# A one-core graph layer: eight edits to the sort of neighbour sums

## The chip, the cores and the metric

The kernel runs on 1 core of one Trainium2 chip. Its metric is the time in microseconds (us) that the core takes for one execution, the median of several runs. Five engines work beside each other and meet at semaphores: PE (TensorE, matmuls into PSUM), DVE (VectorE), ACT (ScalarE), POOL (GpSimd, which also issues indirect DMAs) and SP (SyncE, which issues DMAs).

## The reference, cut to what matters

There are N = 12500 nodes with rows of 128 numbers and E = 412500 edges, sorted by `dst`; `src` is in no order. The stage that the change touches computes the neighbour sums of the first layer:

```
gathered = embeddings[edge_col] * edge_val[:, None]
relevant = jax.ops.segment_sum(gathered, edge_row, num_segments=N_NODES)
...
x = _layernorm(x + _L0_gnn_ref(x, src, dst, edge_weight, L0_gnn_W1, L0_gnn_W2), axis=-1)
x = _layernorm(x + _L1_gnn_ref(x, edge_attr_64, ...), axis=-1)
```

Here `edge_row` is `src` and `edge_col` is `dst`, so rows of x are read in order and must be added up by a key in no order. The second layer is an attention over the same edges; the change leaves it alone.

## The kernel before, in words

The program has five blocks, each ended by all engines together: the preparation (`prepare`, L171), the neighbour sort (`neighbours`, L384), two node stages and the attention. Edges lie in tiles of 128, eight tiles make a group, 101 groups a portion, and there are four portions: 404 groups.

**Preparation.** SP loads the edge lists, VectorE makes marks and relative rows from them (L288 to L317), TensorE turns sources and weights so that an edge stands on a partition. POOL and SP store what later stages read (L223 to L267). VectorE's last instruction is L317.

**First part of the sort (main).** Nodes are in 98 buckets of 128. For each portion VectorE counts the edges of each bucket, one instruction a bucket (`count`, L575), and `plan` (L580) makes bucket starts from the counts on VectorE and TensorE. For portion 0 all 98 counts run ahead of the first group, after VectorE has split the sources into bucket and rest (`hi_col`, `lo_col`, L564 to L569); for the others two counts go into each of 49 groups of the portion before, and `plan_at(q)` (L476) names the group after them. POOL writes zeros into the rounded-up end of every bucket (`pad`, L894, eight indirect DMAs), and ScalarE's queue issues one DMA of 6579 KB with zeros behind the last bucket (`fill_tail`, L852). For portion 0 both stand ahead of the first group; POOL waits for its pads before the first scatter of a portion.

A group then goes through: SP loads eight tiles' windows of x rows (`load_edges`, L502); VectorE makes one-hot masks (`hot_of`, `pick_of`); TensorE expands rows of x to edges (`expand`, L762, L770) and ranks each edge in its bucket (`read`, `settle`); VectorE takes the rank (`position`, L628) and makes row numbers (`rows_of`, L638); ScalarE multiplies by the weight (`drain`, L834); POOL scatters eight tiles of 128 messages into `msg_rows` of the portion (L911). Rows, messages and x windows have two buffers. `rows_of` and `drain` wait once for all eight scatters of the group two before (`scattered`).

**Second part (the pass).** When a portion is whole it is read back in order of buckets, nine tiles a step (`load_back`, L517, 580.5 KB in one DMA). VectorE makes a mask of the nine tiles (`place_of_rows`, L645, L649), TensorE adds them up in three windows of PSUM (`window`, L777 to L789), and VectorE adds each window to `rel_acc` (`keep_window`, L657, L661). `back` and `place` have two buffers. The pass runs LAG = PG + 1 = 102 steps behind the main part (L391): steps 0 to 101 are main alone, 102 to 403 both, and the last 102 the pass alone. Ahead of the first pass step of a portion SP waits until its scatters, pads and fill have landed (`portion_whole`, L541), with later loads behind it in SP's order.

**Order.** Every engine's order is written out by hand in its `body`; `march` (L479) cuts the steps into stretches, runs hooks between them and turns long stretches into loops of two steps. VectorE's step is (L663):

```
if second:
    place_of_rows(c)
    base = load_bases(c, p)
...
```

and then position 0, hot and pick of the next group, position 1 and rows 0, keep_window 0, position 2, pick, keep_window 1, two counts where there are any, position 3 and rows 1, keep_window 2. TensorE's step begins with a load of nine registers (`load_shifts`, L774) and window 0 waits for the mask.

## Time and profile before

| | |
|---|---|
| median of 3 runs | 10278.03 us (10262.82 to 10294.21) |
| profiled execution, its own time | 10279.39 us |
| span of that execution | 10277.8 us |
| busy over the span | PE 71%, DVE 60%, ACT 28%, POOL 65% |
| mean granted clock of TensorE | 0.837 |

The profile has one execution of the program. An instruction's line names engine, source line, operation, and out<-in by the program's names. In square brackets, or behind the last bar, stands the time that the engine was idle before, and whose end released it; "issue" is time in which it waited for nothing that the profile shows. Lines with "SPq" or "ACTq" are DMAs as the engine's queue issues them. Some short matmul records can be missing.

### The profile page before, as it was taken

The numbers are of one execution on the slowest core, as the hardware profiler recorded it, in microseconds if no ns is written. First come the engines' busy times: TensorE is split into PE (matmuls) and PEld (weight loads), VectorE is DVE, ScalarE is ACT, GpSimd is POOL, SyncE is SP. The second block draws the span as 40 slices with busy tenths as digits, with TensorE's granted clock in tenths as the row PEclk, the third lists the DMA queues.
The fourth block names the chain that finished last, engine by engine and source line by source line (L and its number), as shares of the span: only waits on it lengthen the run. The fifth ranks groups of instructions, "written<-read, shape, count | busy, mean of one in ns | idle before, by whom it ended". The sixth has DMA issues, their size and how long they took to land. (4 is left out here: it accounts for less than half of the span.)

```text
span 10277.8 us, 225302 instructions
## 1 busy us (share of the span) xinstructions
PE 7285.3 (71%) x53790; PEld 5940.9 (58%) x53791; DVE 6138.6 (60%) x19338; ACT 2848.9 (28%) x7000; POOL 6716.2 (65%) x6616
## 2 busy tenths in 40 slices
PE   0354556566665666666666688888888888888887
PEld 0343446556564656666555466666666666666665
DVE  6353348655775556556445666666666666666665
ACT  1121222122221222222000244444344444444443
POOL 0576777677776777777100477777777777777771
PEclk5556668777787878778778899999999999999996
DMA  8555456666666666666433577777777777777772
GB/s 100 154 133 159 131 144 183 178 196 180 168 178 185 178 167 184 176 176 179 109 99 108 174 209 208 207 208 208 205 208 207 209 208 209 208 209 206 207 210 68
DMA packets 2425936, 1806.23 MB, mean 176 GB/s; under 512 B 814096, under 2 KB 2167762, under 8 KB 2418930
## 3 DMA queue, kind: packets, MB, share of 16 engines
q1 hardware_dynamic: 1709316, 965.47, 35.8%
q0 software_dynamic: 285632, 699.58, 23.2%
q10 hardware_dynamic: 430895, 140.08, 5.7%
q8 instruction: 40, 0.66, 0.0%
q14 instruction: 53, 0.43, 0.0%
HBM read 1494.68 MB, written 343.52 MB: 179 GB/s over the span
## 5 line engine op out<-in xcount | busy, mean ns | idle before, releaser
L911 POOL DMA_INDIRECT msg_rows<-nb_msg,nb_row x3232 | 3340.9, 1034 | 1317.2 <-issue 981.2
L1508 POOL DMA_INDIRECT kv<-kv_rows,edge_words x3232 | 3253.9, 1007 | 991.4 <-issue 961.4
L745 PE MATMUL rank_ps<-nb_onehot,nb_ones_b 128*128 128x98 bf16 x3232 | 721.2, 246 | 1531.5 <-DVE nb_pos_junk L634 896.5
L745 PEld LDWEIGHTS rank_ps<-nb_onehot,nb_ones_b 128*128 128x128 bf16 x3232 | 362.3, 116 | 1747.4 <-DVE nb_pos_junk L634 1030.4
L789 PE MATMUL win_ps<-nb_place,nb_back 128*128 128x128 f32 x7272 | 1305.4, 329 | 0.0
L789 PEld LDWEIGHTS win_ps<-nb_place,nb_back 128*128 128x128 f32 x7272 | 1292.9, 245 | 11.2
L770 PE MATMUL exp_ps<-nb_x_win,nb_pick 128*128 128x128 f32 x6464 | 1208.7, 349 | 107.6 <-DMA nb_x_win<-in_x 107.6
L770 PEld LDWEIGHTS exp_ps<-nb_x_win,nb_pick 128*128 128x128 f32 x6464 | 1126.2, 262 | 108.9 <-issue 108.8
L843 ACT ACTIVATE nb_msg<-exp_ps,w_col 128x128 f32<-128x128 f32 x3232 | 901.7, 377 | 1028.2 <-PE exp_ps L770 1018.9
L1543 PE MATMUL ring_ps<-pick,q_win 128*128 128x128 f32 x6464 | 972.2, 296 | 220.9 <-DVE pick L1671 193.9
L1906 ACT ACTIVATE acc<-out_ps 128x1022 f32 x808 | 823.9, 1020 | 1079.0 <-DVE acc L1789 668.0
L1543 PEld LDWEIGHTS ring_ps<-pick,q_win 128*128 128x128 f32 x6464 | 820.4, 199 | 461.6 <-DVE pick L1671 218.3
L1608 PE MATMUL out_ps<-put,kv 128*128 128x128 f32 x6464 | 951.9, 291 | 123.0 <-ACT acc L1906 113.6
L1678 DVE TENSOR_TENSOR prod<-ke_ps,q_edge 128x512 f32<-128x512 f32 x808 | 556.8, 689 | 770.0 <-PE ke_ps L1559 504.2
L634 DVE SCALAR_TENSOR_TENSOR nb_pos_junk<-rank_ps,nb_onehot 128x98 f32<-128x98 f32 x3232 | 705.2, 256 | 488.5 <-PE rank_ps L745 471.8
L1608 PEld LDWEIGHTS out_ps<-put,kv 128*128 128x128 f32 x6464 | 797.7, 194 | 267.3 <-ACT acc L1906 214.5
L661 DVE TENSOR_TENSOR rel_acc<-rel_acc,win_ps 128x384 f32 x1212 | 670.2, 553 | 436.7 <-PE win_ps L789 385.2
L838 ACT ACTIVATE nb_msg<-nb_lo_col 128x8 f32 (+1 forms) x404 | 87.5, 217 | 2767.2 <-DMA msg_rows<-nb_msg,nb_row 2673.9
L783 PE MATMUL win_ps<-nb_blank_b 128*128 128x384 bf16 x1212 | 485.0, 400 | 421.8 <-DVE nb_place L649 421.0
L643 DVE CAST nb_row<-nb_pos 128x4 int32<-128x4 f32 x808 | 158.5, 196 | 996.1 <-DMA msg_rows<-nb_msg,nb_row 967.9
L1876 ACT ACTIVATE q_edge<-ring_ps 128x512 f32<-128x512 f32 x808 | 484.2, 599 | 841.7 <-PE ring_ps L1543 824.1
L649 DVE TENSOR_TENSOR nb_place<-iota_n,nb_back 128x1152 f32<-128x1152 f32 x404 | 547.9, 1356 | 192.6 <-DMA nb_back<-msg_rows 183.0
(220 smaller groups left out, 10747.5 us busy)
## 6 DMA issues: line engine op xcount, KB each, us to landing
nb_back<-msg_rows SPq DMA_DIRECT2D x404, 580.5 KB
nb_x_win<-in_x SPq DMA_DIRECT2D x3232, 64.0 KB
q_win<-q_rows SPq DMA_DIRECT2D x3232, 64.0 KB
nb_rel_bc<-rel_x SPq DMA_DIRECT2D x404, 256.0 KB
rel<-rel_flat SPq DMA_DIRECT2D x202, 512.0 KB
attr<-in_edge_attr ACTq DMA_DIRECT2D x804, 128.0 KB
msg_rows<-nb_msg,nb_row POOLq DMA_INDIRECT x3232
kv<-kv_rows,edge_words POOLq DMA_INDIRECT x3232
```

The source lines that it names most:

```text
L634: nc.vector.scalar_tensor_tensor(out=pos_junk[:, i], in0=rank_ps[:, i, :], scalar=1.0, in1=onehot[:, b, j, :], op0=ALU.mult, op1=ALU.mult, ...
L661: nc.vector.tensor_tensor(here, here, win_ps[i], ALU.add).then_inc(kept, 1)
L745: return nc.tensor.matmul(to, lhs, hot_cols, start=False, stop=True, skip_group_check=True)
L770: mm = nc.tensor.matmul(exp_ps[k][:, i, :], pick[:, b, j * P:(j + 1) * P], x_win[:, b, j, :], start=True, stop=True)
L789: mm = nc.tensor.matmul(win_ps[i][:, columns[t]], back[:, b, j, 0:D], place[:, b, j, :], start=False, stop=True, skip_group_check=True)
L843: last = nc.scalar.activation(msg[:, b, j, 0:D], exp_ps[k][:, i, :], ACT.Copy, scale=w_col[:, bass.ds(s.g * G + j, 1)])
L911: pool.indirect_dma_start(out=msg_rows[p], out_offset=bass.IndirectOffsetOnAxis(ap=row[:, b, j:j + 1], axis=0), in_=msg[:, b, j, :], in_of ...
L1508: pool.indirect_dma_start(out=kv[:, 2 * i + u, j, :], out_offset=None, in_=kv_rows, in_offset=bass.IndirectOffsetOnAxis(ap=edge_words[:, i ...
L1543: mm = nc.tensor.matmul(to[:, s, :], q_win[:, u, k % 2 * S + s, :], pick[:, k % 2, s, :], start=True, stop=True)
L1608: nc.tensor.matmul(out_ps[:, 0, columns[s]], msg[:, s, :], put[:, k % 2, s, :], start=(s == 0), stop=True, skip_group_check=True)
L1678: nc.vector.tensor_tensor(prod[:, k % 2], ke_ps[k % 2][:], q_edge[:, k % 2], ALU.mult).then_inc(prod_ready[k], 1)
L1906: nc.scalar.activation(acc[:, :, bass.ds(first + 1, SP - 1)], out_ps[:, :, 1:SP], ACT.Copy).then_inc(out_kept[k], 1)
```

## The change

It does eight things. (1) The split of the sources and the 98 counts of portion 0 move to the end of VectorE's work in the preparation; ScalarE's zeroing of `rel_acc` no longer waits for them. (2) `place_of_rows` of the next pass step stands behind the first `keep_window` of a step, no longer at the start of its own step. (3) The zero fill is issued in eight parts of 102 rows of 8256 bytes, one ahead of each of eight successive groups, for portion 0 at groups 4 to 11, for the others after the pads. (4) LAG is PG + 3. (5) A return is read in three DMAs, each waiting for one window of the step two before. (6) `scattered` has one semaphore for each half group, and `rows_of`, `drain` and the low parts' copy wait half by half. (7) Three semaphores are merged into others. (8) Waits and totals follow these.

```
@@ prepare, VectorE's end
+                hi_wide = flat(w_t[:])[:, 0:T]
+                nc.vector.tensor_scalar(bins[:], iota_n[:, 0:BUCKETS], float(P), None, ALU.mult).then_inc(const_done, 1)
+                nc.vector.tensor_scalar(hi_wide, src_col[:, 0:T], -(P - 1) / 2.0, TO_128, ALU.add, ALU.add
+                                        ).then_inc(const_done, 1)
+                dve.wait_ge(const_done, 5)
+                nc.vector.tensor_scalar(hi_col[:], hi_wide, -TO_128, None, ALU.add).then_inc(const_done, 1)
+                dve.wait_ge(const_done, 6)
+                nc.vector.tensor_tensor(lo_col[:], src_col[:, 0:T], hi_col[:], ALU.subtract)
+                for k in range(BUCKETS):
+                    wait(dve, counted, k - 1)
+                    nc.vector.tensor_scalar(cnt_junk[:, k % 2], hi_col[:, 0:PT], bins[:, k:k + 1], None,
+                                            ALU.is_equal, ALU.add, accum_out=cnt[:, k:k + 1]).then_inc(counted, 1)
@@ neighbours
-    LAG = PG + 1
+    LAG = PG + 3
-        scattered, back_in = ([sem(f"{n}{i}") for i in range(2)] for n in ("scattered", "back_in"))
+        scattered = [[sem(f"scattered{i}{h}") for h in range(2)] for i in range(2)]
+        back_in = [sem(f"back_in{i}") for i in range(2)]
+        def tail_at(q, i):
+            return 4 + i if q == 0 else plan_at(q) + 8 + i
@@ SP
                 def load_back(c, p):
                     b = c.slot
-                    wait(sp, win_done, 3 * (c.g - 1))
-                    sp.dma_start(back[:, b], msg_rows[p][bass.ds((c.g - p * PG) * (PASS * P), PASS * P), :]
-                                 .rearrange("(t p) w -> p t w", p=P)).then_inc(back_in[b], 16)
+                    for i in range(3):
+                        if c.has_from(2):
+                            wait(sp, win_done, 3 * (c.g - 2) + i + 1)
+                        at = (c.g - p * PG) * (PASS * P) + i * (3 * P)
+                        sp.dma_start(back[:, b, 3 * i:3 * i + 3], msg_rows[p][bass.ds(at, 3 * P), :]
+                                     .rearrange("(t p) w -> p t w", p=P)).then_inc(back_in[b], 16)
@@ VectorE
                 def rows_of(s, h):
                     b = s.slot
                     dve.wait_ge(pos_done, s.g * G + 4 * (h + 1))
-                    if h == 0:
-                        wait(dve, scattered[b], (s.uses - 1) * 16 * G)
+                    wait(dve, scattered[b][h], (s.uses - 1) * 64)
@@
                     if second:
-                        place_of_rows(c)
                         base = load_bases(c, p)
@@
                     if second:
                         keep_window(c, 0, base[0])
+                        if not isinstance(s.u, int) or s.lo + s.k < ALL - 1:
+                            place_of_rows(c.plus(1))
@@
-                for k in range(BUCKETS):
-                    count(0, slice(k, k + 1), k % 2, k)
@@ ScalarE
                 def drain(s, k):
                     b = s.slot
-                    if k == 0:
-                        wait(act, scattered[b], (s.uses - 1) * 16 * G)
-                        nc.scalar.activation(msg[:, b, :, D:D + 1],
-                                             lo_col[:, bass.ds(s.g * G, G)].rearrange("p (j a) -> p j a", a=1), ACT.Copy)
+                    wait(act, scattered[b][k], (s.uses - 1) * 64)
+                    nc.scalar.activation(msg[:, b, 4 * k:4 * k + 4, D:D + 1],
+                                         lo_col[:, bass.ds(s.g * G + 4 * k, 4)].rearrange("p (j a) -> p j a", a=1), ACT.Copy)
@@
                         act.dma_start(msg_rows[q][bass.ds(at, TAILS * P), :]
-                                      .rearrange("(t a r) w -> t a (r w)", a=8, r=ROWS16),
-                                      zeros[0:TAILS, :].rearrange("t (a x) -> t a x", a=1)
-                                      .to_broadcast([TAILS, 8, ROWS16 * MW])).then_inc(tail_filled, 16)
+                                      .rearrange("(t a r) w -> t a (r w)", a=8, r=ROWS16)[:, i, :],
+                                      zeros[0:TAILS, :]).then_inc(tail_filled, 16)
@@
-                fill_tail(0)()
-                march(act, [plan_at(q) for q in range(1, PORTIONS)], body,
-                      [(2, store_offsets)] + [(plan_at(q), fill_tail(q)) for q in range(1, PORTIONS)])
+                march(act, [tail_at(q, i) for q in range(PORTIONS) for i in range(8)], body,
+                      [(2, store_offsets)] + [(tail_at(q, i), fill_tail(q, i)) for q in range(PORTIONS) for i in range(8)])
@@ POOL
-                                in_=msg[:, b, j, :], in_offset=None).then_inc(scattered[b], 16)
+                                in_=msg[:, b, j, :], in_offset=None).then_inc(scattered[b][j // 4], 16)
```

## Rows read from the trace of the kernel before

**Rows 1.** Windows by stage; columns: stretch, us, busy us by engine, clock, DMA, GB/s

```profile
317.30:1447.00 1129.70, 570.34 (x3191) 467.35 (x3191) 473.38 (x2290) 235.43 (x896) 807.75 (x816) 0.61 0.50 138
1447.00:4950.00 3503.00, 2273.19 (x16062) 2065.60 (x16061) 2208.15 (x7979) 737.60 (x2722) 2557.66 (x2440) 0.79 0.64 178
4950.00:5563.00 613.00, 392.34 (x2121) 360.81 (x2121) 298.47 (x404) 0.00 (x0) 0.05 (x1) 0.76 0.38 98
```

**Rows 2.** Costliest groups of POOL, 3900 to 4850 us, in the merged stretch

```profile
L911 POOL DMA_INDIRECT msg_rows<-nb_msg,nb_row x685 | 720.5, 1052 | 231.3 <-issue 216.9 <-DVE nb_row L643 11.9 <-ACT nb_msg L843 2.4
```

**Rows 3.** Timeline, 137 to 365 us; columns: start, us, engine, line, operation, idle before

```profile
137.66 1.84 DVE L556 TENSOR_SCALAR nb_bins<-iota_n 128x98 f32<-128x98 f32 x1 [54.60 <-PEq L215]
...
141.01 1.77 DVE L564 TENSOR_SCALAR rel_acc<-src_col 128x3232 f32<-128x3232 f32 x1
...
148.88 1.05 DVE L577 TENSOR_SCALAR_CACHE_REDUCE nb_cnt_junk<-nb_hi_col,nb_bins 128x808 bf16<-128x808 bf16 x1
...
247.87 1.03 POOL L898 DMA_INDIRECT msg_rows<-nb_zeros,nb_pad_row  x1 [107.28 <-DVE nb_pad_row L598]
...
317.27 0.99 POOL L911 DMA_INDIRECT msg_rows<-nb_msg,nb_row  x1 [57.25 <-DMA msg_rows<-nb_zeros,nb_pad_row]
...
341.85 0.96 POOL L911 DMA_INDIRECT msg_rows<-nb_msg,nb_row  x1 [4.63 <-DVE nb_row L643]
...
364.19 0.96 POOL L911 DMA_INDIRECT msg_rows<-nb_msg,nb_row  x1 [12.54 <-ACT nb_msg L843]
```

**Rows 4.** Costliest groups of DVE up to 250 us: the counts of portion 0

```profile
L577 DVE TENSOR_SCALAR_CACHE_REDUCE nb_cnt_junk<-nb_hi_col,nb_bins 128x808 bf16<-128x808 bf16 x98 | 95.6, 1051 | 0.0
```

**Rows 5.** DMA queues, 247 to 317 us: packets, MB, share of 16 engines

```profile
q0 software_dynamic: 1024, 6.47, 31.9%
```

**Rows 6.** Waits of POOL around the fills of portions 1 to 3: total, times, longest

```profile
POOL msg_rows L911 <- DVE nb_row L643: 37.3, 5, 36.1
...
POOL msg_rows L911 <- ACT nb_msg L843: 50.1, 4, 33.0
...
POOL msg_rows L911 <- ACT nb_msg L843: 58.8, 3, 45.8
```

**Rows 7.** DMA queues, 846 to 927 us, a fill: q10 ScalarE's, q1 SP's

```profile
q10 hardware_dynamic: 821, 6.74, 26.0%
...
q1 hardware_dynamic: 3000, 1.82, 8.2%
```

**Rows 8.** Waits of POOL, 2600 to 2660 us, at a change of portion

```profile
POOL msg_rows L911 <- DVE nb_row L643: 7.3, 3, 6.7
```

**Rows 9.** Timeline of a merged step with counts, 2798 to 2814 us

```profile
2798.72 0.55 DVE L661 TENSOR_TENSOR rel_acc<-rel_acc,win_ps 128x384 f32 x1
...
2801.08 1.06 PE L770 MATMUL exp_ps<-nb_x_win,nb_pick 128*128 128x128 f32 x8
...
2808.44 0.40 SPq L520 DMA_DIRECT2D nb_back<-msg_rows  x1
...
2810.91 0.56 DVE L661 TENSOR_TENSOR rel_acc<-rel_acc,win_ps 128x384 f32 x1
...
2812.33 1.06 PE L770 MATMUL exp_ps<-nb_x_win,nb_pick 128*128 128x128 f32 x8
```

**Rows 10.** Timeline, 4950 to 4957 us: a return and the mask that waits for it

```profile
4951.77 1.08 SPq L520 DMA_DIRECT2D nb_back<-msg_rows  x2
4956.08 1.36 DVE L649 TENSOR_TENSOR nb_place<-iota_n,nb_back 128x1152 f32<-128x1152 f32 x1 [14.04 <-DMA nb_back<-msg_rows]
```

**Rows 11.** Costliest groups, 4956 to 5563 us, windows alone

```profile
L789 PE MATMUL win_ps<-nb_place,nb_back 128*128 128x128 f32 x1818 | 358.8, 353 | 0.0
...
L783 PE MATMUL win_ps<-nb_blank_b 128*128 128x384 bf16 x303 | 128.2, 423 | 228.9 <-DVE nb_place L649 228.9
```

**Rows 12.** Timeline of TensorE: first matmul behind its register loads, two merged steps

```profile
2795.29 0.21 PE L745 MATMUL rank_ps<-nb_onehot,nb_ones_b 128*128 128x98 bf16 x1 [0.96 <-issue]
...
4203.40 0.26 PE L745 MATMUL rank_ps<-nb_onehot,nb_ones_b 128*128 128x98 bf16 x1 [0.29 <-issue]
```

More of the change, by code:

```diff
@@ L163, in build_gnn @@
             w_col = sb("w_col", [P, TP])
+            hi_col = sb("hi_col", [P, T], BF16)
+            lo_col = sb("lo_col", [P, T])
+            bins = sb("bins", [P, BUCKETS])
+            cnt = sb("cnt", [P, BUCKETS])
+            cnt_junk = sb("cnt_junk", [P, 2, PT], BF16)
+            counted = mid.enter_context(nc.semaphore("counted"))
             prepare(nc, locals())
@@ L317, in _ @@
                 nc.vector.tensor_copy(src_t[:].rearrange("p c e -> p (c e)"), src_col[:]).then_inc(vec, 1)
+                counted = e["counted"]
+                T, PT, BUCKETS = e["T"], e["PT"], e["BUCKETS"]
+                hi_col, lo_col, bins, cnt, cnt_junk = e["hi_col"], e["lo_col"], e["bins"], e["cnt"], e["cnt_junk"]
+                hi_wide = flat(w_t[:])[:, 0:T]
[10 more added lines that the diff above has]
+                                            ALU.is_equal, ALU.add, accum_out=cnt[:, k:k + 1]).then_inc(counted, 1)
             @block.tensor
@@ L365, in uses, with has_from @@
         return self.u + ((self.lo + self.k) // 2 + 1)
+    def has_from(self, n):
+        return not isinstance(self.u, int) or self.lo + self.k >= n
     def has(self, at):
@@ L390, in neighbours @@
     rel_acc, passed = e["rel_acc"], e["passed"]
-    LAG = PG + 1
+    hi_col, lo_col, bins, cnt, cnt_junk = e["hi_col"], e["lo_col"], e["bins"], e["cnt"], e["cnt_junk"]
+    LAG = PG + 3
     PTP = PG * PASS
@@ L416, in neighbours @@
         off_q = sb("off_q", [TP // 32, 8, 4], I32)
-        hi_col = sb("hi_col", [P, T], BF16)
-        lo_col = sb("lo_col", [P, T])
-        bins = sb("bins", [P, BUCKETS])
         bins_b = sb("bins_b", [P, BUCKETS], BF16)
@@ L488, in scattered_by @@
         def scattered_by(p, parity):
-            return sum(1 for g in range((p + 1) * PG) if g % 2 == parity) * 16 * G
+            return sum(1 for g in range((p + 1) * PG) if g % 2 == parity) * 16 * 4
         with nc.Block() as block:
@@ L543, in act_on @@
                         for b in range(2):
-                            sp.wait_ge(scattered[b], scattered_by(p, b))
+                            for h in range(2):
+                                sp.wait_ge(scattered[b][h], scattered_by(p, b))
                         sp.wait_ge(padded, 128 * (p + 1))
-                        sp.wait_ge(tail_filled, 16 * (p + 1))
+                        sp.wait_ge(tail_filled, 128 * (p + 1))
                     return act_on
@@ L555, in _ @@
                 bases = [dve.alloc_register(f"window_start{i}") for i in range(3)]
-                nc.vector.tensor_scalar(bins[:], iota_n[:, 0:BUCKETS], float(P), None, ALU.mult).then_inc(consts, 1)
                 nc.vector.tensor_scalar(bins_b[:], iota_n[:, 0:BUCKETS], float(P), None, ALU.mult).then_inc(consts, 1)
@@ L702, in offsets, with first_place @@
                 def offsets():
-                    dve.wait_ge(firsts_in, 16)
+                    dve.wait_ge(marks_placed, 32)
                     nc.vector.tensor_tensor(off_q[:], first_q[:], first_q[:, :, 0:1].to_broadcast([TP // 32, 8, 4]),
-                                            ALU.subtract).then_inc(offs_ready, 1)
+                                            ALU.subtract).then_inc(consts, 1)
                 def plan_hook(q):
                     return lambda: plan(q)
-                for k in range(BUCKETS):
-                    count(0, slice(k, k + 1), k % 2, k)
+                def first_place():
+                    dve.wait_ge(msg_ready, 2)
+                    place_of_rows(Turn(0, 0, 0))
                 plan(0)
@@ L723, in _ @@
                 shifts = [pe.alloc_register(f"row_shift{t}") for t in range(PASS)]
-                pe.wait_ge(consts, 13)
+                pe.wait_ge(consts, CONSTS)
                 def plan(q):
@@ L923, in _ @@
                 for b in range(2):
-                    pool.wait_ge(scattered[b], scattered_by(PORTIONS - 1, b))
+                    for h in range(2):
+                        pool.wait_ge(scattered[b][h], scattered_by(PORTIONS - 1, b))
 def tables_hook(eng, tables, p):
```

36 lines of the change are left out of this document (14 added, 22 removed).

## The prediction

> **What bounds the kernel now.** I first read the windows by stage. The neighbour sort holds three stretches with different limits: scatters alone (317 to 1447 us), scatters merged with the windows of the portion before (1447 to 4950) and windows alone (4950 to 5563) [rows 1]. Then the costliest groups of POOL. In the merged stretch POOL spends 720.5 us on 685 indirect scatters in 950 us and is idle 231.3 us, of which 216.9 us is "issue", the fixed 0.3 us ahead of each one [rows 2]. So POOL's descriptor work sets the pace: 950 / 685 x 8 = 11.1 us a group of eight. A change can gain only where POOL is stopped, or where it has nothing to do. I therefore read the chain up to its first scatter, POOL's waits, and the windows-only stretch. Shorter waits of ScalarE or VectorE inside the merged stretch gain nothing, as long as POOL stays fed.
>
> **First counts in the preparation.** VectorE is done with the preparation at about 83.1 us and is idle 54.6 us until the block ends [rows 3]. The 98 counts take 95.6 us [rows 4], and they begin only afterwards, at 148.88 [rows 3]. After the change VectorE goes on at 83.1. The wide rounding, its subtraction and the low part cost about 7.1 us (in the old place they start at 141.01 [rows 3], two short conversions follow, and the first count comes at 148.88), the bins 0.2, the counts 95.6: it ends at 186.1. The block now ends with VectorE, not with the stores, at about 186.6. What stays ahead of the plan is 11.2 us in the old order (137.7 to 148.9) less the 7.3 moved: 3.9 us. From the end of the counts to the first pad is 3.4 us (244.5 to 247.87). First pad: 186.6 + 3.9 + 3.4 = 193.9 instead of 247.9, **-54 us**. So 54 of the 96 us of counts are hidden behind the stores, and the rest is still on the path.
>
> **The first zero fill leaves the start.** POOL waits 57.25 us for its eight pads, until 317.27 [rows 3]; in that time the 6.6 MB fill from ScalarE's queue runs beside them. Afterwards the pads are issued until 206. Their landing is bounded by 4.3 us (a return of 580 KB [rows 10]) and the old 57. POOL's queue, mostly pads, took 31.9% of 16 engines over 70 us [rows 5], 22 us of all engines; the copy of the marks, until now hidden behind the counts, runs beside it. 22 us and part of that copy give a first scatter at about 222: 317 - 222 = **-95 us** with the 54 above (bounds -54 and -107). The waits of 4.63 and 12.54 us ahead of the third and fourth group [rows 3], while the fill drains, go too: **-16**.
>
> **Fills of the other portions.** Each one stops POOL once for long: 36.1, then 50.1 and 58.8 us in all [rows 6], 145 us; with small ones around it I take 147. The fill moves 26.0% of 16 engines x 81 us = 21 us of all engines, 2.6 us for each part. In eight parts, one ahead of each group's drain on ScalarE (28% busy over the span, so the issues are hidden there), it can slow a group only by what the engines cannot take. Evenly spread: 64% of 11.1 us [rows 1] is 7.1, and 7.1 + 2.6 = 9.7 us stay below 11.1, so nothing is lost. The other end is that eight parts stop POOL as long as the whole did, 147. While the fill runs, the loads' queue falls to 8.2% [rows 7] and starves, though the engines have room on average: the load is uneven, and the even end too good. But a part holds a queue for an eighth of the time, and loads go out a group ahead. I take about a quarter of the whole's cost, 40. **-147 + 40 = -107.** The first fill now runs in groups 4 to 11, 8 us by the same quarter with fewer loads beside it, and the storing of offsets loses its cover, some 5: **+13** (bounds 0 and 49, a third of the 147).
>
> The Trainium skill (page "DMA: Bandwidth & Descriptors", section on why a DMA increments its semaphore by 16) states that a DMA runs on the largest number of engines up to 16 that divides the slowest dimension of its patterns. By that rule a fill whose slowest dimension is 102 rows runs on six engines, before and after: 7.0 us of each of these for a part, 14.1 in a merged group of 11.1, and 5.2 + 7.0 = 12.2 in an unmerged one of 10.5, an estimate of 62 us instead of 40, so a sum 22 us higher. The trace agrees as far as it goes: 26.0% of 16 engines [rows 7] are 4.2 engines' full time, less than six.
>
> **Returns two groups later.** At a change of portion the SP queue waits for the whole portion's scatters and holds the next group's loads behind it; POOL then waits 7.3 us [rows 8], and 7.6 at the next change. With two groups more in between these scatters have landed. Two changes give 14.9 less about 2 of fixed gaps, the first taken alike: **-18** (bounds -25 and 0). Two groups pass from the merged stretch to the others, near nothing.
>
> **Placing masks a step ahead, merged stretch.** place_of_rows(c+1) now stands in VectorE's queue behind the first keep_window of c, ahead of two positions, a pick, two windows and in some groups two counts; TensorE's settle and POOL's rows wait for these. Its return must be there a good half step earlier. In a group with counts the second expand ends at 2802.14 and the return is issued at 2808.44 [rows 9], behind eight row loads on SP; landing 4.3 us later [rows 10], at 2812.7. The first keep of that step ends at 2811.47: a wait of 1.3 us that is not there today. From a first keep's end (2799.27) to the next step's last expand (2813.39) are 14.1 us; in them VectorE waits for TensorE, and I estimate that TensorE, running on during the new wait, saves 1.2 of these. The loop of two steps is then 12.9 + 10.6 = 23.5 us, or 11.7 a group against 11.1 now. Bounds: nothing, and twice that wait, 2.6 us a group. I take 0.5 x 96 groups with counts = **+48**. In the other 200 merged groups the two counts (2.0 us) are missing from the loop, 21.5 / 2 = 10.7, below POOL's 11.1: 0. SP's two more issues a group (0.4 us each) lie in its waits for expands; ScalarE's second copy of low parts (0.2 us) in its idle time. Half-group semaphores free rows and messages earlier, but POOL, not its suppliers, sets the pace: 0.
>
> **Windows alone.** From 4956 to 5563, 101 groups take 6.0 us each. TensorE is busy 392 us [rows 1], 3.9 each; it stands 228.9 us [rows 11] waiting for the mask, 16 of it at the start, 2.1 a group. Masks a step ahead take that wait away. Late next: TensorE's own register loads between groups (a pause of 0.96 us, or 0.29 where matmuls were queued ahead [rows 12]), and the return's 4.3 us, which two slots cover at 4.8 us a group. VectorE needs 298 / 101 = 3.0 us. I take a pause of 0.9: 101 x 4.8 = 483 instead of 607, **-124** (bounds 0 and -212).
>
> **Sum.** -95 - 16 - 107 + 13 - 18 + 48 - 124 = -299. Against the profiled execution's own 10279.4 us (span 10277.8): about 9980. That run stands 1.4 us above the median of the runs shown, so nothing is corrected.
>
> **Rivals.** *Parts as costly as the whole (0.14).* Parts follow each other at 10.5 us; the whole took the 81 us of rows 7's window, 10 us for an eighth. If a part holds the loads as the whole did, the 147 us stay and the first fill brings some 35 instead of 13 into the run: 9980 + 107 + 22 = 10110. For it: the 8.2% of the loads' queue; against: loads go out a group ahead, and only one part is in flight. (The rule of the Trainium skill quoted above speaks for it too.) *The windows gain nothing (0.12).* The loads of registers at each group and loop end take the place of the mask: 9980 + 124 = 10100. For it: pauses under "issue" on TensorE [rows 12]; against: 0.29 where work is queued. *The mask's wait rules the merged stretch (0.08), slower.* If the return lands some 3 us later than the 4.3 of a quiet queue (it is behind eight row loads and now in three pieces), the loop is 26 to 27 us with counts, 24.5 without: 13.3 and 12.3 a group against 11.1. Price 96 x 2.2 + 200 x 1.2 = 450 us instead of 48: 10380. It turns the sign when the mean merged group passes 12.3 us (299 + 48 + 31 over 300 groups = 1.26 more). Against it: POOL is never short there today. *The parts cancel (0.03):* two of these together, some 10270. The forecast case keeps 0.63.
>
> **How the numbers follow.** 0.3%, 31 us, is about what a measurement of this kernel can tell from no change. The forecast's own bounds give 9860 to 10080; the next two cases reach 10140; above lies 0.11 or so, below a few per cent. Range 9850 to 10140. Faster: 0.63 + 0.14 + 0.12 less a little for two misses at once, 0.87; same 0.05; slower 0.08.
>
> **What would show it.** First scatter near 222 us and no wait of over 20 us on POOL around a fill; the merged stretch at 11.1 us a group, 11.6 with counts, with VectorE's mask waiting for the return; windows alone at 4.8 us a group and no wait for the mask. It is wrong if POOL's idle time in the merged stretch grows beyond "issue", if loads still starve beside the parts, or if the windows stay at 6.0 us.

## The result, and the profile after

The changed kernel takes 10135.22 us (median of 4 runs, 10132.55 to 10152.6) against 10275.7 us for the kernel before beside it: a ratio of 0.9866, 95% interval 0.9847 to 0.9884. It is faster by 1.3%, some 140 us, where the forecast had 299. The profiled run has a span of 10133.6 us, 144.2 below that of before. First the same three stretches as in [rows 1]; the last one is cut to where every group is alone (columns: stretch, us, busy us of PE, PEld, DVE, ACT, POOL, clock, DMA share, GB/s):

```profile
229.00:1323.00 1094.00, 558.81 (x3269) 469.32 (x3267) 482.70 (x2350) 266.06 (x1014) 815.93 (x817) 0.64 0.55 152
1323.00:5016.00 3693.00, 2323.48 (x16013) 2100.04 (x16012) 2185.61 (x7943) 750.39 (x3015) 2543.34 (x2438) 0.77 0.62 169
5040.00:5400.00 360.00, 241.95 (x1912) 222.95 (x1911) 258.88 (x365) 0.00 (x0) 0.00 (x0) 1.00 0.59 150
```

The stretch of scatters alone starts 88 us earlier and is 36 us shorter. The merged stretch has become 190 us **longer** (3693 against 3503 us), and in the windows alone the granted clock is 1.00 (2.4 GHz). The merged stretch is where the forecast gain was lost. The waits from 3900 to 4850 us show it (cut):

```profile
...
DVE nb_place L671 <- DMA nb_back<-msg_rows: 190.5, 45, 6.5
...
DVE nb_pos_junk L657 <- PE rank_ps L770: 170.9, 140, 2.9
...
POOL msg_rows L933 <- ACT nb_msg L867: 57.0, 24, 3.4
POOL msg_rows L933 <- DVE nb_row L665: 29.9, 63, 1.8
```

The mask (L671) waits 190.5 us for its return; before, POOL waited for no engine beyond its fixed gap [rows 2], and now it stands 57.0 us for messages and part of 29.9 us for rows (the fixed gaps are in both numbers). In the same 950 us it issues 652 scatters instead of 685. The row of before held something that the forecast read past: its 216.9 us of "issue" [rows 2] are not all the fixed 0.3 us, but hold six stops of 3.2 to 4.6 us between the first and the second scatter of a group, one every 14 groups. The first of them (timeline of POOL before):

```profile
3961.53 0.96 POOL L911 DMA_INDIRECT msg_rows<-nb_msg,nb_row  x1 [4.14 <-issue]
```

Without them a group there took 10.85 us, not 11.1; what causes them no row shows. One step of the changed kernel shows how the wait reaches POOL (timeline of VectorE, a merged group with counts; columns as in [rows 3]):

```profile
2794.69 0.56 DVE L683 TENSOR_TENSOR rel_acc<-rel_acc,win_ps 128x384 f32 x1
2797.30 1.36 DVE L671 TENSOR_TENSOR nb_place<-iota_n,nb_back 128x1152 f32<-128x1152 f32 x1 [2.06 <-DMA nb_back<-msg_rows]
...
2802.49 0.55 DVE L683 TENSOR_TENSOR rel_acc<-rel_acc,win_ps 128x384 f32 x1
2805.80 0.26 DVE L657 SCALAR_TENSOR_TENSOR nb_pos_junk<-rank_ps,nb_onehot 128x98 f32<-128x98 f32 x1 [2.75 <-PE rank_ps L770]
```

After the first keep VectorE stands 2.06 us for the return. At the next step's start it stands 2.75 us for TensorE's rank: the mask, which used to be made there, is no longer in that gap. Both stops lie on one chain with the positions, the picks and the expansion, and SP issues the next return only after that expansion. Groups take 12.53 us with counts (groups 207 to 250) and 11.70 without (310 to 395), against 11.07 and 11.11 before.

In the windows alone the step worked better than forecast (costliest groups of TensorE, 5040 to 5400 us; compare [rows 11]):

```profile
L814 PE MATMUL win_ps<-nb_place,nb_back 128*128 128x128 f32 x1639 | 226.9, 275 | 0.0
L808 PE MATMUL win_ps<-nb_blank_b 128*128 128x384 bf16 x273 | 89.7, 329 | 118.1 <-DVE rel_acc L683 76.4 <-DVE nb_place L671 41.6
```

A window's matmul takes 275 ns instead of 353, at a clock of 1.00 instead of 0.76, and a group 3.95 us instead of 6.02. What TensorE waits for now is VectorE's keep (76.4 us), the mask only for 41.6.

The start, POOL's timeline:

```profile
195.92 1.03 POOL L920 DMA_INDIRECT msg_rows<-nb_zeros,nb_pad_row  x1 [4.24 <-DVE nb_pad_row L621]
...
228.90 0.99 POOL L933 DMA_INDIRECT msg_rows<-nb_msg,nb_row  x1 [20.84 <-DMA msg_rows<-nb_zeros,nb_pad_row]
```

The first pad stands at 195.9 (forecast 193.9) and the first scatter at 228.9 (forecast 222). But POOL stops again for the next groups (6.20 us ahead of the second, 9.74 ahead of the fourth): the first twelve take 153.6 us, against 140.5 before, where I had expected 137.

### The profile page after: what moved, and what is told of

It is laid out like the page before. It is cut to its first block and busy times, and to the rows that moved or that the text cites. A ratio compares the mean times of both kernels' runs of the same rounds, so it can differ in the third digit from the quotient of the medians.

```text
span 10133.6 us, 229290 instructions
## 1 busy us (share of the span) xinstructions
PE 7223.7 (71%) x53790; PEld 5895.2 (58%) x53791; DVE 6114.5 (60%) x19338; ACT 2890.6 (29%) x7404; POOL 6704.0 (66%) x6616
## 5 line engine op out<-in xcount | busy, mean ns | idle before, releaser
L867 ACT ACTIVATE nb_msg<-exp_ps,w_col 128x128 f32<-128x128 f32 x3232 | 923.7, 369 | 3049.8 <-PE exp_ps L795 3031.7
L814 PE MATMUL win_ps<-nb_place,nb_back 128*128 128x128 f32 x7272 | 1233.3, 316 | 0.0
L814 PEld LDWEIGHTS win_ps<-nb_place,nb_back 128*128 128x128 f32 x7272 | 1221.7, 233 | 5.2
L671 DVE TENSOR_TENSOR nb_place<-iota_n,nb_back 128x1152 f32<-128x1152 f32 x404 | 547.9, 1356 | 606.8 <-DMA nb_back<-msg_rows 605.4
L1793 DVE TENSOR_TENSOR put<-iota_n,put_words 128x512 f32<-128x512 f32 x808 | 564.0, 698 | 132.4 <-issue 132.4
L1766 DVE TENSOR_TENSOR kv<-kv,weight 128x512 f32<-128x512 f32 x808 | 556.2, 688 | 77.5 <-ACT weight L1911 76.6
L1578 PE MATMUL ke_ps<-ident,kv 128*128 128x128 f32 x3232 | 459.2, 288 | 177.0 <-DMA kv<-kv_rows,edge_words 176.5
```

What stands on the lines that cost most here:

```text
L814: mm = nc.tensor.matmul(win_ps[i][:, columns[t]], back[:, b, j, 0:D], place[:, b, j, :], start=False, stop=True, skip_group_check=True)
L867: last = nc.scalar.activation(msg[:, b, j, 0:D], exp_ps[k][:, i, :], ACT.Copy, scale=w_col[:, bass.ds(s.g * G + j, 1)])
L1793: nc.vector.tensor_tensor(put[:, k % 2], iota_n[:].rearrange("p (a e) -> p a e", a=1).to_broadcast([P, S, P]), put_words[:, c.slot, 0, k * ...
```

## The experiments

Fifteen kernels ran, in four sets (1 to 4, 5 to 8, 9 to 12, 13 to 15); a ratio is to the kernel before as it ran beside the set, and the brackets hold its 95% interval. "Group" numbers are mean times between the first scatters of neighbouring groups, from the one trace of each run. How far two such traces differ by themselves shows in run 15: its code behind the start is that of run 2, and from group 101 to the last it takes 3344.8 us against 3331.8, 13 us more.

**1. The masks back at their step's start, everywhere.**

```
 def body(s, lo):            # VectorE
     if second:
+        place_of_rows(c)
         base = load_bases(c, p)
...
         keep_window(c, 0, base[0])
-        if not isinstance(s.u, int) or s.lo + s.k < ALL - 1:
-            place_of_rows(c.plus(1))
...
```

> The changed kernel with the mask again made at the start of its own step, in the merged stretch and in the windows alone; all else as changed. The changed kernel's merged group takes 12.5 us with counts and 11.5 to 12.0 without, against 11.0 to 11.2 before; I put this, some 270 us over 300 groups, on the mask's new place. Theory A (the mask, a step ahead, waits for its return and everything behind it on VectorE waits too) and theory B (the mask no longer fills the time in which TensorE loads its registers at the start of a step) both say: merged groups back to 11.0 to 11.2 us, windows alone back from 4.3 to about 6.0 us a group, so 10135 - 270 + 175 = about 10040. Rival C (something else slows the merged stretch: returns in three pieces, half-group semaphores, parts of the fills): merged groups stay at 11.5 to 12.5 and only the windows' gain is lost, 10135 + 175 = about 10310.

10001.7 us, ratio 0.9752 [0.9736, 0.9769]: faster than the change itself. Merged groups take 10.89 us with counts (206 to 253) and 10.67 without (307 to 403), the windows alone 6.00. So rival C falls: it is the masks alone that slow the merged stretch. From group 101 to the last one it takes 3335.4 us here and 3684.5 in the changed kernel: placing masks ahead costs **349 us** there and gives 206 back in the windows. The other edits, which the forecast had at about -102 in this stretch (84 of the 107 for two of the three fills, and the returns' 18), give 157 against before (3492.8).

**2. Masks ahead in the windows alone.**

```
 def body(s, lo):
     if second:
+        if main:
+            place_of_rows(c)
         base = load_bases(c, p)
...
-        if not isinstance(s.u, int) or s.lo + s.k < ALL - 1:
+        if not main and (not isinstance(s.u, int) or s.lo + s.k < ALL - 1):
             place_of_rows(c.plus(1))
...
-    [(LAG, first_place)]
+    [(LAG, first_place), (NG, lambda: place_of_rows(Turn(NG - LAG, 0, 0)))]
```

(`first_place` keeps only its wait.)

> The changed kernel with the mask at the start of its own step while groups are still scattered, and a step ahead only in the windows alone (the first such step makes its own mask too). Theories A and B: merged groups back to 11.0 to 11.2 us, windows alone stay at 4.3 us: 10135 - 270 = about 9865, faster than both kernels. Rival C: no change, about 10135.

9797.93 us, 0.9549 [0.9533, 0.9565]: both halves came as expected in kind (10.65 to 10.94 us a merged group and 3.95 in the windows), and the time 67 us lower than expected. The two gains add up, and this kernel is the base of the runs below. In its POOL row from 3700 to 4600 us the stops are gone again; none of these waits is longer than 0.3 us:

```profile
L934 POOL DMA_INDIRECT msg_rows<-nb_msg,nb_row x677 | 694.0, 1025 | 206.5 <-issue 168.9 <-DVE nb_row L665 34.5 <-ACT nb_msg L868 3.0
```

**3. Returns ahead of loads.** In SP's body `load_back` stands before `load_edges`; the masks stay a step ahead.

```
 def body(s, lo):            # SP
+    if has_pass(lo):
+        load_back(s.plus(-LAG), (lo - LAG) // PG)
     if lo < NG:
         load_edges(s)
...
-    if has_pass(lo):
-        load_back(s.plus(-LAG), (lo - LAG) // PG)
```

> The changed kernel, mask a step ahead everywhere, but SP issues a group's return ahead of the loads of that step instead of behind them. The return then goes out some 4 to 5 us earlier, more than the 1.2 to 2.3 us for which VectorE waits for it. Theory A: the mask's wait vanishes and merged groups fall to 11.1 to 11.4 us, so about 9890. Theory B: the mask's wait vanishes, VectorE then waits as much longer for TensorE's ranks, and merged groups stay near 12 us, about 10135. A loss is possible where the loads, now behind the return's own wait for windows, come too late.

9952.41 us, 0.9697 [0.9681, 0.9713]. Now the return lies ready 5 us before the mask, which does not wait at all; half of the loss is back (merged 3501 us), but groups stay at 11.3 us. And POOL never stands longer than its fixed gap here. Its row from 3800 to 4700 us, then one group's timeline (POOL, and VectorE's mask beside it):

```profile
L933 POOL DMA_INDIRECT msg_rows<-nb_msg,nb_row x637 | 707.7, 1111 | 194.2 <-issue 189.4 <-ACT nb_msg L867 3.4 <-DVE nb_row L665 1.5
```

```profile
4203.99 0.96 POOL L933 DMA_INDIRECT msg_rows<-nb_msg,nb_row  x1 [0.30 <-issue]
...
4205.03 1.35 DVE L671 TENSOR_TENSOR nb_place<-iota_n,nb_back 128x1152 f32<-128x1152 f32 x1
...
4205.26 2.00 POOL L933 DMA_INDIRECT msg_rows<-nb_msg,nb_row  x1 [0.30 <-issue]
```

Neither theory had this: one scatter takes 2.00 us instead of 0.96, just while VectorE makes the mask. In this run the seventh scatter of a group meets the mask nearly every time (mean 1.87 us). Of the 680 scatters of groups 310 to 394, the 85 with over 0.6 us of a mask beside them took 1.57 to 1.93 us on average (by amount of overlap), the 547 without any 1.01. In groups 310 to 394 the eight scatters of a group take 8.89 us, against 8.23 in run 1, and a group 11.33 against 10.67: the scatters are the whole difference. In the kernel before it was the same, 1.73 us at 0.9 to 1.3 us of overlap against 0.99, but only 42 scatters met so much of a mask; most masks fell partly into POOL's 0.3 us gaps or over two scatters. The Trainium skill (page "SBUF — State Buffer", section "SBUF: two separate sides") says that a VectorE instruction with two SBUF inputs and a GpSimd instruction that reads SBUF share one port pair under an exclusive lock. The trace agrees in kind, with 1.0 us added to a scatter by a mask of 1.35; that it is this lock no run shows by itself.

**4. Masks without a return.**

```
 def place_of_rows(c):
-    dve.wait_ge(back_in[b], c.uses * 48)
...
-        back[:, b, :, D:D + 1].to_broadcast([P, PASS, P]), ALU.is_equal
+        lo_col[:, 0:PASS].rearrange("p (a e) -> p a e", e=1).to_broadcast([P, PASS, P]), ALU.is_equal
...
 def window(c, i):
     if i == 0:
         pe.wait_ge(placed, c.g + 1)
+        pe.wait_ge(back_in[b], c.uses * 48)
```

> The changed kernel with masks made from a constant column instead of the bucket keys that come back with the returned rows, so that VectorE needs no return for them; TensorE waits for the return instead, ahead of the first window of the step. What it leaves out: the windows sum rows by constant keys, so the neighbour sums are not those of the reference; all the work is done in the same amounts. Theory A: with VectorE's wait for the return gone, merged groups fall to 11.1 to 11.4 us, about 9890. Theory B: they stay near 12 us, about 10135, as the mask stands in the second half of the step as before.

9882.96 us, 0.9629 [0.9613, 0.9645], as theory A had it. Merged stretch 3414.5 us: of the 349 us, **270 are the wait for the return**, 79 remain. POOL's row from 3700 to 4600 us:

```profile
L934 POOL DMA_INDIRECT msg_rows<-nb_msg,nb_row x653 | 702.6, 1076 | 199.2 <-issue 180.3 <-DVE nb_row L665 12.5 <-ACT nb_msg L868 6.4
```

In groups 310 to 394 POOL's gaps are 0.30 to 0.32 us everywhere and its eight scatters take 8.62 us instead of the 8.20 of run 2: what remains in groups without counts is again scatters beside the mask.

**5. A fill part on more engines.**

```
-.rearrange("(t a r) w -> t a (r w)", a=8, r=ROWS16)[:, i, :], zeros[0:TAILS, :])
+n = TAILS * P // ROWS16 // 16        # 51
+lo, hi = min(7 * i, n), min(7 * i + 7, n)
+.rearrange("(t a r) w -> t a (r w)", t=16, r=ROWS16)[:, lo:hi, :],
+ zeros[0:16, :].rearrange("t (a x) -> t a x", a=1).to_broadcast([16, hi - lo, ROWS16 * MW]))
```

> The kernel with masks ahead in the windows alone (9798 us), and each zero fill cut another way: the 816 chunks of 16 rows lie as 16 blocks of 51, and a part takes 7 chunks (the last part 2) of every block, so that the slowest dimension of a part is 16 instead of 102. In the kernel it is built on, groups beside a part of the fill take 12.4 (groups 4 to 12), 10.7 (56 to 66), 13.1 (158 to 168) and 14.5 us (260 to 269) against 10.5 and 10.8 elsewhere: some 16 + 2 + 23 + 33 = 74 us. Theory by the rule on engines (the Trainium skill, page DMA: Bandwidth & Descriptors, section on why a DMA increments its semaphore by 16): a part that runs on 16 engines instead of 6 is no longer the longest transfer of a group, most of the 74 us go: about 9740. Rival: the parts cost what they cost by their bytes and by the order of transfers behind them, whatever the shape: no change, 9798.

9896.61 us, 0.9633 [0.9617, 0.9649]: **slower** by 0.9% than run 2; groups 4 to 12, 56 to 66, 158 to 168 and 260 to 269 take 15.0, 13.3, 16.3 and 16.2 us. The DMA queues beside one part, first run 2 (3170 to 3180 us), then this one (3208 to 3218):

```profile
q10 hardware_dynamic: 108, 0.84, 25.1%
q1 hardware_dynamic: 1070, 0.49, 18.1%
```

```profile
q10 hardware_dynamic: 125, 0.92, 91.7%
...
q1 hardware_dynamic: 98, 0.05, 1.6%
```

The part does spread (91.7% of 16 engines instead of 25.1%), as the rule of the Trainium skill on a DMA's slowest dimension says (page "DMA: Bandwidth & Descriptors", section on why a DMA increments its semaphore by 16). But it moves no more: 0.92 MB in 10 us against 0.84, its pieces take 1.25 us each instead of 0.38 (means over all parts), and the loads' queue falls from 0.49 MB to 0.05. Of these two shapes the one on fewer engines was the better: it left the others to the loads. Whether the pieces are slow because more engines run or because the zeros now come from 16 partitions instead of 102 was not tried.

**6. Fills of portions 1 to 3 whole again** (one DMA each at the first part's place):

```
+if q > 0:
+    act.dma_start(msg_rows[q][bass.ds(at, TAILS * P), :].rearrange("(t a r) w -> t a (r w)", a=8, r=ROWS16),
+                  zeros[0:TAILS, :].rearrange("t (a x) -> t a x", a=1).to_broadcast([TAILS, 8, ROWS16 * MW]))
...
+    return
```

> The kernel with masks ahead in the windows alone (9798 us), with the fills of portions 1 to 3 again in one DMA each, issued at the place of their first part; the first fill stays in eight parts. My step was -107 for the spreading: about 9905. By the rows of before and of the kernel it is built on (18.3 against 11.9 us over six groups, and 18.6 against 12.2 over seven, 14.5 against 12.1 over six, less the 58 us that the parts cost) it is nearer +40 to +90. Rival (parts as costly as the whole): no change, 9798.

9859.63 us, 0.959 [0.9574, 0.9606]: 42 us above run 2 by the ratios, 62 by the medians. POOL's one wait of 55.7 us at the last fill is back, where the parts stop it six times for 36.8 in all. The parts are cheaper than the whole, by about half of what I had. (The two traces lie 103 us apart, but they are the fastest execution of run 2 and the slowest of this one.)

**7, 8, 9. One return of 580 KB; whole-group semaphores; returns one group later instead of three.** Each on run 2: `load_back` with one DMA behind the last window of two groups earlier; `rows_of` and `drain` wait for both halves; `LAG = PG + 1`.

> The kernel with masks ahead in the windows alone (9798 us), with each group's rows returned by one DMA of 580 KB, as before, instead of three of a third. With the masks put back, merged groups take 10.7 us instead of the 11.1 of before, which my prediction did not have: something in the change other than the masks gives 0.45 us a group, 130 us in all. Theory R (three returns): merged groups go back to 11.1 us, about 9930. Rival S (half-group semaphores): no change in the merged stretch, 10.7 us, about 9798. In the windows alone one return waits for the last window of two groups earlier instead of the first: up to 1 us a group more, 100 us, under either.

> The kernel with masks ahead in the windows alone (9798 us), with VectorE's rows and ScalarE's messages of both halves waiting for all eight scatters of the group two before, as the kernel before did, instead of each half for its own four. Theory S (half-group semaphores give the 0.45 us a merged group that the prediction did not have): merged groups go back to 11.1 us, about 9930. Rival R (three returns): no change, 9798. The prediction put this edit at 0, on the ground that POOL and not its suppliers sets the pace.

> The kernel with masks ahead in the windows alone (9798 us), with returns one group behind the portion's end instead of three, as before. The prediction put the two groups at -18 (stops of POOL at the changes of portion): then about 9816. Rival: the two groups also give the part of the merged stretch's gain that neither returns in thirds nor half-group semaphores explain (0.2 to 0.4 us a group): about 9880.

One return: 9835.7 us, 0.9566 [0.9546, 0.9585]. Merged groups stay (10.78 to 10.96 us), so theory R falls; the windows alone go from 3.95 to 4.52 us, 58 us. Whole-group semaphores: 9824.98, 0.9562 [0.9546, 0.9578]; merged groups without counts 10.93 instead of 10.65, all merged groups 36 us together, so theory S, which had 130 us, falls too. `LAG` back: 9851.09, 0.9574 [0.9552, 0.9596]; merged stretch 52 us longer. Of these 19 stand at the changes of portion (groups 100 to 106, 200 to 206 and 303 to 307 take 12.3, 12.2 and 11.8 us for 10.9, 10.9 and 11.0), about the 18 that were forecast; most of the rest stands in groups beside the fills, where run 15 differs from run 2 as well. By the intervals none of the three is clear of run 2; by the traces they are worth 58, 36 and 52 us, with some 13 us of doubt in each.

**10. The mask in nine pieces** (merged steps only, on run 2):

```
+for t in range(PASS):
+    last = nc.vector.tensor_scalar(place[:, b, t], iota_n[:], back[:, b, t, D:D + 1], None, ALU.is_equal)
```

> The kernel with masks ahead in the windows alone (9798 us), with the mask of a merged step made by nine comparisons of one column block each (one operand of 128 columns and a scalar per partition) instead of one comparison of two operands of 1152. In the two kernels that only took away VectorE's wait for the return, POOL no longer stood still, yet merged groups took 11.1 and 11.3 us against 10.7 with the mask at the step's start: single scatters took up to 2 us instead of 0.96. Theory D: a scatter that POOL writes while VectorE makes the mask is lengthened by it, because both operands of the mask come from the same memory side as POOL's; nine comparisons with one operand don't do that, and a merged group falls by some 0.3 us, about 9700 (if the nine take up to 2 us together, VectorE still has time: 8.1 of 10.7 us busy). Rival: the scatters are lengthened by something else that stands at that place of the step, merged groups stay at 10.65, or get longer because VectorE has more to do: 9798 or above.

9770.58 us, 0.95 [0.9478, 0.9522]. In groups 310 to 394 the eight scatters take 8.02 us instead of 8.20, a group 10.46 instead of 10.64; with counts nothing changes (10.90). The 134 scatters with over 0.6 us of a mask beside them take 0.98 us, the 489 without any 1.01: the nine comparisons do not lengthen a scatter. The ratio lies 50 us below that of run 2, which stands in another set; by the traces the merged stretch is 24 us shorter than in run 2 and 37 shorter than in run 15. POOL's row from 3700 to 4600 us, to read against that of run 2:

```profile
L942 POOL DMA_INDIRECT msg_rows<-nb_msg,nb_row x690 | 690.8, 1001 | 210.2 <-issue 178.3 <-DVE nb_row L665 28.3 <-ACT nb_msg L876 3.7
```

**11, 12. Smaller pieces; sixteen parts.** A part in pieces of 2 KB (a broadcast of a quarter of the zeros); a fill in sixteen parts with pieces of 4 KB.

> The kernel with masks ahead in the windows alone (9798 us), with each part of a fill written in pieces of 2 KB instead of 8 KB, on the same engines in the same order. In the kernel it is built on a part keeps 4 to 5 engines busy for 8 to 10 us with pieces of 0.38 us each; in the one with parts of 16 blocks 13 to 14.5 engines for the same 10 us with pieces of 1.25 us, loads beside it fell from 35 to 90 GB/s to 7 to 37, and groups beside a part took 2 to 3 us more. Theory Q: a load's pieces wait behind the fill's on the same engine, so shorter pieces let them through sooner: of the 74 us that groups beside parts cost, half or more goes, about 9750. Rival W: the part takes the path to memory for as long as its bytes need, whatever the size of the pieces: no change, 9798.

> The kernel with masks ahead in the windows alone (9798 us), with each fill in sixteen parts of half the size (pieces of 4 KB), one ahead of each of sixteen groups. If a part costs a group what it takes beyond the room in that group, half the bytes per group leave it below the room: of the 74 us nearly all goes, about 9735. If each part costs by its bytes, no change in all: 9798.

9777.93 us, 0.9504 [0.9483, 0.9525], and 9812.14 us, 0.9526 [0.9496, 0.9555]. In the traces groups beside parts cost some 65 us with small pieces, against 74, and sixteen parts stop POOL ten times for 33.2 us at the last fill instead of six times for 36.8. Inconclusive for the pieces, a miss for the sixteen parts, which in all cost no less than eight, as a cost by their bytes would have it.

**13. Masks ahead, no return, nine pieces** (run 4 with the comparisons of run 10 everywhere).

> The changed kernel with masks a step ahead everywhere and no wait for a return (made from a constant column, TensorE waits for the return, as in the run that did so with the one comparison: 9883 us, merged groups 11.07 us without counts), and each mask made by nine comparisons of one operand. What it leaves out: the windows sum rows by constant keys, so the neighbour sums are not those of the reference; the amounts of work are the same. Theory D (what is left of the loss once the return's wait is gone is scatters lengthened by the two-operand mask): merged groups fall from 11.07 to 10.5 us, about 9780. Theory B (it is TensorE's register load without cover): merged groups stay at 11.0 or above, 9880 or more.

9890.11 us, 0.9641 [0.9626, 0.9656]: the time is theory B's, but the groups give two answers. Merged groups without counts fall from 11.06 to 10.47 us, as theory D had it: there the rest of the loss was the two-operand mask beside the scatters. Groups with counts rise from 11.18 to 11.79, and POOL stands for messages (2600 to 3050 us):

```profile
POOL msg_rows L933 <- ACT nb_msg L867: 44.7, 19, 3.2
```

With the same nine pieces at the step's start (run 10) such a group takes 10.90. So where VectorE is fullest, the place costs 0.9 us with nine pieces even without any return to wait for. That fits theory B; that it is TensorE's register load, and not only the longer mask ahead of the positions, was not separated. In the windows alone the nine pieces (one mask then takes 1.85 us instead of 1.35, from its first start to its last end) make a group 4.45 us.

**14. The findings together**: run 2 with nine-piece masks in the merged stretch and 2 KB pieces.

> Masks at their step's start with nine comparisons in the merged stretch, a step ahead with one comparison in the windows alone, fills in eight parts of 2 KB pieces. If the gains of the single runs add up (-28 and -20 by medians, -50 and -46 by ratios to the kernel before): 9700 to 9750; if they were noise of the fills' places: 9770 to 9800. The whole change with its one mis-placed mask moved back.

9750.3 us (5 runs), 0.9501 [0.9488, 0.9514], 5.0% below the kernel before and clear of run 2's interval. But runs 10 and 11 stand at the same ratio by themselves: by ratios their gains do not add. By medians the time lies at the edge of the adding case (9750), which settles nothing, as the sets differ.

**15. The first counts back behind the preparation** (on run 2).

```
-for k in range(BUCKETS):     # prepare
-    wait(dve, counted, k - 1)
-    nc.vector.tensor_scalar(cnt_junk[:, k % 2], hi_col[:, 0:PT], ...).then_inc(counted, 1)
...
+for k in range(BUCKETS):     # neighbours
+    count(0, slice(k, k + 1), k % 2, k)
```

> The kernel with masks ahead in the windows alone (9798 us, first scatter at 226 us), with the first counts again behind the preparation's block. The prediction put the counts at -54 of the -95 us of the start: first scatter at 280, about 9852. Rival: the start is set by the pads and the marks' copy, which now run beside something else, and the counts' place gives less than half: 9825 or below.

9801.59 us, 0.9555 [0.954, 0.957]: no difference to run 2. The first scatter comes at 270.2 instead of 225.9, but group 101 at 1333.7 against 1323.1: 34 of the 44 us are won back by then, 30 of them in the first twelve groups, which take 10.3 us each here. What TensorE waits for tells why: first run 2 from 225 to 390 us, then this run from 270 to 430:

```profile
PE exp_ps L796 <- DMA nb_x_win<-in_x: 73.4, 6, 19.3
```

```profile
PE exp_ps L794 <- DMA nb_x_win<-in_x: 28.1, 3, 23.8
```

The copies of the marks and the stores of offsets, which the counts used to hide, run into the first groups' loads once the counts are out of the way: in this run SP issues the 16 copies of 208 KB at 149 to 160 us and ScalarE's queue the two offset stores of 1664 KB at 257 to 262, all ahead of the first scatter. In run 2 the copies go out at 219 to 232 us, about the first scatter at 226, with the next windows of x behind them in SP's queue (from 238.8), and the stores at 246 to 248. The gain was given back a few groups later.

## Why the prediction went wrong where it did

The direction held, and the time fell just inside the range (9850 to 10140); the size of the gain did not hold. That the range held is luck: large misses of opposite sign met in it. By the traces the time up to group 101 changed by -124.5 us (forecast about -121: -95 - 16 + 13, and -23 for the fill of portion 1, 36 less a third of 40), the merged stretch by +192 (about -54) and what lies behind it by -211 (-124). By the prediction's own steps:

- **Masks a step ahead, merged stretch: the step that failed.** Forecast +48; measured +349 (run 1 against the change). The mechanism was the one I wrote down, a wait for the return inside a loop of two steps, but the loop was sized too short and the yardstick was wrong. (Means over each stretch, from the trace of the changed kernel.) Return leg, from the last expand to the landing: 10.6 us forecast, 11.1 with counts and 11.4 without in the trace. From the landing to the mask: nothing forecast, 0.5 and 0.6 measured. From the mask to the last expand of the next step: 12.9 us with counts (10.9 without) forecast, 13.5 (11.4) measured, since TensorE saved only about half of the 1.2 us that I let it save; it had also lost the mask that covered its pause. Loops of 25.1 and 23.4 us instead of 23.5 and 21.5. And the 10.7 us a group that I set against POOL's 11.1 for 200 groups was no cover: the other edits had brought POOL to 10.7 to 10.9, so each tenth of the loop counted. Nor was 11.1 POOL's own work even before, as I read [rows 2]: without the stops shown above it was 10.85. My third rival named this (450 us at 13.3 and 12.3 us a group); the mean merged group is 12.2 (stops at fills included), just under the 12.3 from which I let the sign turn. I gave it 0.08 because "POOL is never short there today", which says nothing of a loop that the change itself closes.
- **Windows alone.** -124 forecast, -206 measured. The wait went as said; I kept TensorE at 3.9 us a group, but with shorter pauses (118.1 us in 360, longest 1.7, instead of 228.9 in 607) it was granted 1.00 (2.4 GHz) instead of a mean of 0.76 (between 1.2 and 2.4 GHz) and needs 2.7 (241.95 us in 360 us of 3.95 us groups). The thirds of a return, costed at nothing, give 0.57 us a group of it (run 7, where the clock was 0.95). This one outran its forecast and hid much of the first miss.
- **The start.** First scatter -88 for -95, with the counts' share -44 for -54. But "-16" for the third and fourth group and "+13" together became +13 instead of -3, and of the counts' share about 11 us were left at group 101 (run 15). The step left out what stood behind the counts: named as a copy that "runs beside", not as a queue ahead of the loads.
- **Fills.** A quarter of the whole's cost for the parts was too good: -107 forecast, -42 to -62 measured (run 6). Groups beside parts lost 58 us in portions 1 to 3 in run 2, and 16 in the first. The rule of the Trainium skill that I set beside it ("DMA: Bandwidth & Descriptors", the same section) came nearer (62 instead of 40), though run 5 speaks against its reason: there the parts ran on more engines (and from fewer partitions), and their cost more than doubled (some 167 us instead of 74, by the groups beside them).
- **Returns two groups later** (-18) and **half-group semaphores** (0): the traces of runs 9 and 8 give -52, 19 of it at the changes of portion, and -36, with some 13 us of doubt in each. All of the edits but the masks gave 157 us in the merged stretch. By one trace each, undoing them singly takes back 56 (fills, run 6), 52, 36 and 4 (thirds, run 7). But about 61 us of the 157 are POOL's stops under "issue" (shown with the result): 19 before, together 63.5 us beyond the fixed gap, and 2 with 2.7 us in run 1. None of these undoings brings them back (9 us at most, run 9), so what removed them stays open. With them the parts come to 209 us, more than the 157, so the four numbers can't all be the edits' own.

Of the 349 us, 270 are shown to be the return's wait (run 4). The other 79 are, in groups without counts, scatters lengthened by the mask (runs 3, 4, 10, 13); in groups with counts the mask's place takes part too (run 13), by the lost cover of TensorE's pause as I think, in a share that was not separated.

## What to carry to other kernels

Moving work a step ahead is right where its engine has nothing else to do, and wrong where the engine feeds the bound one and the input comes late: follow the moved instruction's input back, and if its issue waits for something queued behind the instruction, a loop has been closed whose length must be compared with the pace that the rest of the change makes possible, not with today's. One branch on the stage gave here both gains, 9798 us instead of 10135. An early gain counts only at a point after all that it pushes ahead of itself has drained.

## What the runs showed of the hardware that was not expected

- An indirect DMA's descriptor work on POOL takes 0.96 us by itself and 1.93 on average beside 0.9 to 1.3 us of a VectorE comparison of two f32 operands of 1152 (run 3); beside nine comparisons with one operand it takes 0.98 (run 10).
- A part of a zero fill took 7 to 11 us for 0.84 MB with 4 to 5 engines busy (run 2) and 9 to 11 us for 0.92 MB with 13 to 14.6 (run 5), with pieces of 0.38 and 1.25 us: the shape on more engines, which also read its zeros from fewer partitions, took room from the loads and gave the fill nothing.
- In the windows alone the granted clock was 0.76 where TensorE stood about 2.1 us for the mask in each group of 6.0 us (run 1) and 1.00 (2.4 GHz) where its stops were 1.7 us at most in groups of 3.95 (the changed kernel); the same 128-column matmul took 353 and 275 ns.
